# Depthwise convolution behind an attention layer: the first image's chunks transposed once and repeated through DRAM, the second image's repeated on ScalarE

## The chip, the cores and the metric

The kernel runs on 8 cores of one Trainium2 chip. Each core takes 2 of the 16 images and shares nothing with the others. The metric is the device time of the slowest core in microseconds (us). The kernel before was timed three times: 533.18, 533.51 and 534.43 us, median 533.51.

## The reference

For each image (384 channels, 32 x 32 positions, float32) the reference computes two layers with a residual each:

```python
x = x + _L0_conv_ref(_gn(x), qkv_w, proj_w, proj_b)          # attention: 12 heads of 32, 1024 tokens, softmax, projection
x = x + _L1_conv_ref(_gn(x), weight_coord, radius, weights)  # depthwise 11 x 11 convolution
# the kernel of channel c is a sum over 4 points p:  weights[c, p] * tent_p(dy, dx),
# tent_p = relu(1 - |offset from point p| / radius_p), the same for all channels
```

`_gn` is a group normalisation (32 groups, mean and variance over a group's 12 channels and all positions). Since the four tents are common to all channels, the convolution can be done as a matrix product in which positions and points are contracted: a matrix with a row for every pair of point and position and a column for every channel holds `weights[c, p] * normalised_x[c, position]`, and the tents are the other matrix.

## The kernel before, in words

Both layers of both images are one program. The attention is worked in 6 blocks (2 images x 3 groups of 4 heads), each of 16 steps; a step is 4 score matmuls (L1043), their exponentials on ScalarE (ACT, L1283), the sums of the exponentials over steps (L807, on GpSimd (POOL), in steps 84 to 95 on VectorE (DVE)), and the product with the values (`pv`, L1058, two steps at a time). Every few steps the sums go through a matmul for the softmax's denominators (`den`, L1070). Score matmuls for the row maxima (`smax`, L1022, read by L1539) run one block ahead and are done at about step 84. There are 96 steps in all.

The convolution of one image is worked in 24 chunks: 3 blocks of 128 channels, 8 chunks of 4 image rows each. For a chunk,

- `weigh` (L1226 on ACT, L1364 on POOL) writes the chunk's 128 positions four times, once for each point, each time with `weights * rstd` and `weights * shift` as scale and bias: 512 columns of `zw`;
- `turn` (L1091) transposes them on TensorE in four pieces of 128 x 128 into one PSUM bank (L1098);
- `turn_out` (L1306 on ACT, L1585 on DVE) copies the bank to SBUF (`z`, 128 rows of point and position, 4 x 128 columns);
- `conv` (L1101) multiplies: four pieces, each with `z` as weights and a slice of the tent matrix as the moving side, added up in a PSUM bank for a window of output rows (L1118). A chunk at an image's edge has fewer output rows: 9 for the first and last chunk of a block, 13 for their neighbours, 14 for the other four;
- `outputs` (L1596) adds a finished window to the layer's input on DVE, and the whole block is stored by SyncE (SP).

`schedule()` writes one list of jobs; every engine runs its own jobs in the order of that list. Inside the attention, the function `woven` places side jobs between score matmuls by due times in steps. In the kernel before, chunks 0 to 19 of the first image are woven into steps 82.5 to 96 (`CONV_FROM`, `CONV_BESIDE`); chunk 20 stands behind the attention; then come the second image's six projection tiles (`proj`, L1153), chunk 21, the statistics for the second image's normalisation (`gn`, L1081 to L1088, then `rstd` on POOL, `shift` and `norm_weights` on ACT), chunks 22 and 23, and all 24 chunks of the second image. A chunk is transposed two chunks ahead of its `conv`.

SP issues all DMAs of this part in the order of the list: for each half of a block the softmax's denominators go to DRAM (`den_rows`) and come back repeated over 128 partitions (`rden`, L959, a read whose pattern is 4 heads x 32 repeats x 512 numbers), `load_y` brings the second image's input (L931), and `store` writes results (L963). POOL multiplies by the denominators (`divide`, L1385), and ACT and POOL split the result into a high and a low part for the projection (`attn_hi` L1335, `attn_rest` L1420).

Of the kernel before, what the change touches and what calls it, by code (L numbers as in the profile page):

```python
# [12 lines left out]
P = 128  # L13
# [3 lines left out]
CT = C // P  # L17
# [71 lines left out]

def z_on_act(b, c):  # L90

    return Z_ON_ACT[b][c % 3] > 0


def z_count(b, c):

    return sum(z_on_act(b, c) == z_on_act(n // CHUNKS, n % CHUNKS) for n in range(CHUNKS * b + c + 1))
# [28 lines left out]
GN_LINKS = [5, 6]  # L126
# [21 lines left out]
def schedule():  # L148
# [21 lines left out]
    def norm_y(b):  # L170
        return group_norm(b, 1) + [("norm_weights", b)]

    def weigh_first(b):
        return [("weigh", b, c) for c in range(ZW_RING)]
# [4 lines left out]
    def turned(b, c):  # L179
        return [("turn", b, c), ("turn_out", b, c)]  # L180
# [4 lines left out]
    def conv(b, c):  # L185

        jobs = []
        if c == 0:
            jobs += turned(b, 0) + turned(b, 1)
        if c + 4 < CHUNKS:  # L190
            jobs += [("weigh", b, c + 4)]
        jobs += ended(b, c - 1)
        if c + 2 < CHUNKS:
            jobs += turned(b, c + 2)
        jobs += [("conv", b, c)]
        if c == CHUNKS - 1:
            jobs += ended(b, c)
        return jobs

# [130 lines left out]
    spread(start - 5, start, weigh_first(0))  # L330
    spread(start, LAST, [job for c in range(CONV_BESIDE) for job in conv(0, c)])
# [164 lines left out]
PE_COST = {"qk": .7, "v": .55, "proj": .72, "pv": .98, "den": .98, "turn": .5, "conv": 1.36, "max_rows": .2, "gn": .2}  # L496
ACT_COST = {"qk_hi": .5, "v_out": .4, "copy_acc": .5, "copy_den": .5, "weigh": 1, "norm_x": .5, "xn_hi": .5,
            "attn_hi": .5}
DVE_COST = {"qk_lo": .6, "proj_out": .7, "stats": .6, "turn_out": .6, "outputs": .6, "invert": .25}
READ_BY = {"qk_hi": "qk", "v_out": "v", "proj_out": "proj", "turn_out": "turn"}  # L500
READ_LAG = 0.18
ROWS_AHEAD = 13
PACK_FROM = 0.75
MAX_SLACK = 4
MAX_RATE = 4.12
# [13 lines left out]
MAX_EARLY = 5.05  # L519
PACK_EARLY = 1.4  # L520
WARM = (14, 5, 9)
QK_AHEAD = 3
QK_STEPS = {1: (1.0, 3.2), 2: (5.7, 12.5), 3: (22.8, 30.2), 4: (36.8, 42.5), 5: (55.2, 63.1)}
X_STATS = (0.3, 5.2)
X_NORM = (10.8, 22.0)
V_SECOND = (41.6, 51.0)
PROJ_STEPS = ((51.7, 54.7), (62.5, 65.5))
CONV_FROM = 82.5
CONV_BESIDE = 20
CONV_LAST = 21  # L530
CONV_NORM = 22
# [4 lines left out]
READ_OUT = {"qk_lo": "qk", "v_out": "v", "proj_out": "proj", "turn_out": "turn"}  # L536
# [87 lines left out]
def build(nc, x, out, wqkv, wproj, bproj, gavg, ident, convw, coord, radius, lin_x, band, lin_y, band_y):  # L624
    x_b = x.rearrange("b (p t) n -> b p t n", p=P)
    out_b = out.rearrange("b (p t) n -> b p t n", p=P)
    with ExitStack() as ctx:
# [6 lines left out]
        def sem(name):  # L634
# [10 lines left out]
        convw_s = sb("convw_s", [P, CT, POINTS])  # L645
# [32 lines left out]
        z = stage[:].rearrange("q a n -> q (a n)")[:, 0:Z_RING * ACROSS * P].rearrange(  # L678
            "q (r h c) -> q r h c", r=Z_RING, c=P).bitcast(F32)
# [24 lines left out]
        wscale = sb("wscale", [P, CT, POINTS])  # L704
        wshift = sb("wshift", [P, CT, POINTS])
# [72 lines left out]
        SMALL_LOADS = 9  # L778
# [79 lines left out]
        def wait_read(pe, tile):  # L858
# [41 lines left out]
        def _(sp):  # L900
# [8 lines left out]
            for dst, src in ((ident_s, ident), (bproj_s, bproj), (convw_s, convw), (coord_s, coord),  # L909
# [50 lines left out]

            def store(b, ct):
# [10 lines left out]
            parts = {"store_rows": store_rows, "den_out": spread_den, "den_back": repeat_den, "load_x": load_x, "load_y": load_y, "pack": pack,  # L972
# [689 lines left out]
```

## Time and profile before

| | |
|---|---|
| median of 3 runs | 533.51 us |
| the profiled execution | 533.33 us |
| its span on the slowest core (core 3) | 531.5 us |
| TensorE matmuls | 513.4 us busy, 97% |
| VectorE, ScalarE, GpSimd | 374.4, 310.4, 395.1 us busy |
| DMA | 35.08 MB, mean 66 GB/s |

The span is the time from the first to the last instruction on core 3; 1.8 us of the execution lie outside it. A matmul's end in the trace is modelled: the matmuls overlap, so a duration of 0.4 us can stand for 0.235 us of the engine's time. What a matmul costs is read from the chain of waits, where consecutive pieces of one engine are laid end to end.

### The profile page before, as it was taken

Reading aid. Unit: us, or ns where it says so; the run is one execution under the profiler, and the core shown is the slowest. Engines: PE = TensorE matmul, PEld = TensorE weight load, DVE = VectorE, ACT = ScalarE, POOL = GpSimd, SP = SyncE. Lnnn points to the kernel's source line nnn. Section 1 sums busy time; section 2 is a strip of 40 time slices with the busy share of each in tenths; the row PEclk is TensorE's granted clock in tenths of the full one; section 3 lists DMA queues with packets and bytes.
Section 4 is the critical chain, followed back from the end, with each engine's and each line's share of the span. In section 5 each row is a group of like instructions: output and inputs, shape, how many; then the busy total and the mean of one; then the engine's idle time right before and its main releaser. Section 6 shows DMA issues by size and latency. Waiting matters only on the chain.

```text
span 531.5 us, 8478 instructions; the slowest of 8 cores (528.3 to 531.5 us)
## 1 busy us (share of the span) xinstructions
PE 513.4 (97%) x2878; PEld 345.9 (65%) x2878; DVE 374.4 (70%) x631; ACT 310.4 (58%) x603; POOL 395.1 (74%) x310
## 2 busy tenths in 40 slices
PE   5979999999999999999999999999999999998997
PEld 5868655644565456677665666544467776787997
DVE  3689996676766777656587668777765678674654
ACT  2811665678665665667656645566877687406450
POOL 5510499989999789999997996799997454317560
PEclk9999999999999999999999999999999999998999
DMA  7381381015500253006070005410000101301111
GB/s 221 89 196 41 121 193 46 2 60 123 135 6 9 74 120 81 1 2 190 23 167 22 1 22 120 108 35 1 22 3 21 41 2 60 120 0 41 41 41 40
DMA packets 21027, 35.08 MB, mean 66 GB/s; under 512 B 7224, under 2 KB 9720, under 8 KB 20984
## 3 DMA queue, kind: packets, MB, share of 16 engines
q1 hardware_dynamic: 20840, 34.15, 24.4%
q10 hardware_dynamic: 144, 0.39, 0.4%
q8 instruction: 23, 0.38, 0.3%
q14 instruction: 20, 0.16, 0.1%
HBM read 12.23 MB, written 3.24 MB: 29 GB/s over the span
## 4 chain that ended last, share of the span: by engine, by line
PE 76%; DVE 9%; DMA 6%; SPq 4%; ACT 2%; issue 2%; POOL 1%; ACTq 0%; DVEq 0%; POOLq 0%
PE acc_o L1058 14%; PE side L1118 9%; PE side L1043 8%; PE side L1022 8%; DVE halfmax L1539 7%; PE side L1010 6%; PE score_t L1043 5%; PE score_t L1022 4%; PE acc_d L1070 4%; SPq L940 3%; PE side L1153 3%; PE score_t L1098 2%; DMA qp<-maxrow 2%; PE score_t L1153 2%; PE side L1098 2%
## 5 line engine op out<-in xcount | busy, mean ns | idle before, releaser
L1539 DVE TENSOR_REDUCE halfmax<-side 128x1 f32<-128x512 f32 x236 | 155.5, 682 | 57.7 <-PE side L1022 57.0
L807 POOL TENSOR_TENSOR probsum<-probsum,probs 128x1024 f32<-128x1024 f32 x72 | 170.4, 2433 | 0.0
L1283 ACT ACTIVATE probs<-side 128x512 f32<-128x512 f32 x232 | 132.0, 601 | 56.4 <-PE side L1043 54.5
L807 POOL TENSOR_TENSOR probsum<-probs 128x1024 f32<-128x1024 f32 x48 | 114.0, 2406 | 51.5 <-ACT probs L1283 51.5
L1022 PE MATMUL side<-kp,qp 96*128 96x512 f32 x236 | 96.1, 418 | 2.5 <-DMA qp<-stage 1.9
L1043 PE MATMUL side<-qp,kp 97*128 97x512 f32 x232 | 93.4, 410 | 0.8 <-DMA qp<-maxrow 0.4
L1539 DVE TENSOR_REDUCE halfmax<-score_t 128x1 f32<-128x512 f32 x121 | 80.8, 681 | 17.2 <-PE score_t L1022 17.1
L1058 PE MATMUL acc_o<-probs,v 128*32 128x512 f32 x768 | 92.3, 598 | 0.0
L1283 ACT ACTIVATE probs<-score_t 128x512 f32<-128x512 f32 x121 | 72.2, 601 | 33.4 <-PE score_t L1043 32.0
L1022 PEld LDWEIGHTS side<-kp,qp 96*128 96x128 f32 x236 | 44.4, 189 | 36.6 <-issue 19.6
L1118 PE MATMUL side<-tent,stage 128*128 128x182 f32 (+5 forms) x288 | 55.5, 337 | 0.0
L1043 PEld LDWEIGHTS side<-qp,kp 97*128 97x128 f32 x232 | 43.8, 189 | 14.2 <-DVE halfmax L1539 2.5
L1043 PE MATMUL score_t<-qp,kp 97*128 97x512 f32 x121 | 50.7, 419 | 1.5 <-DMA qp<-maxrow 0.9
L1118 PEld LDWEIGHTS side<-tent,stage 128*128 128x128 f32 x288 | 49.6, 195 | 3.6 <-issue 0.8
L1022 PE MATMUL score_t<-kp,qp 96*128 96x512 f32 x121 | 49.2, 415 | 1.0 <-DMA kp<-zw 0.8
L1058 PEld LDWEIGHTS acc_o<-probs,v 128*32 128x32 f32 x768 | 19.9, 109 | 44.4 <-issue 31.5
L1368 POOL TENSOR_TENSOR pool_carrier<-halfpow 128x1 f32<-128x1 f32 x48 | 12.5, 260 | 33.5 <-PE side L1098 17.2
L1022 PEld LDWEIGHTS score_t<-kp,qp 96*128 96x128 f32 x121 | 22.7, 189 | 15.6 <-issue 6.3
L1230 ACT ACTIVATE zw<-v,wshift,wscale 128x128 f32<-128x128 f32 x48 | 20.4, 484 | 16.0 <-PE score_t L1098 11.3
L1043 PEld LDWEIGHTS score_t<-qp,kp 97*128 97x128 f32 x121 | 22.9, 189 | 9.1 <-issue 2.1
L1070 PE MATMUL acc_d<-probsum,ones_s 128*32 128x512 f32 x208 | 27.1, 593 | 0.3 <-DVE probsum L807 0.3
L1539 DVE TENSOR_REDUCE halfmax<-acc_d 128x1 f32<-128x512 f32 x27 | 18.5, 685 | 8.7 <-PE acc_d L1022 8.7
(187 smaller groups left out, 784.0 us busy)
## 6 DMA issues: line engine op xcount, KB each, us to landing
qp<-stage SPq DMA_DIRECT2D x72, 128.0 KB, 2.4
kp<-zw SPq DMA_DIRECT2D x69, 128.0 KB, 2.4
rden<-den_rows SPq DMA_DIRECT2D x11, 256.0 KB
attn<-in_x SPq DMA_DIRECT2D x4, 512.0 KB, 4.5
y_first<-in_x SPq DMA_DIRECT2D x6, 256.0 KB, 5.9
y_first<-in_x SPq DMA_DIRECT2D x3, 512.0 KB, 6.8
out_y<-y_first SPq DMA_DIRECT2D x3, 512.0 KB, 2.7
v<-in_x SPq DMA_DIRECT2D x3, 512.0 KB, 5.6
```

The costliest lines, as they stand in the source:

```text
L807: e.tensor_tensor(total, before, probs[:, u % PROB_RING, heads, :], ALU.add).then_inc(done, 1)
L1010: mm = pe.matmul(ps[:], w[:, ct, col:col + P], xn[:, ct, q:q + QN], start=(ct == 0 and part == 0), stop=(ct == CT - 1 and part == 2))
L1022: pe.matmul(ps[:], qp[0:3 * D, s, t // MT, j, t % MT * P:(t % MT + 1) * P], kp[0:3 * D, s, j, keys * QN:(keys + 1) * QN], start=True, stop ...
L1043: pe.matmul(ps[:], kp[0:3 * D + 1, s, j, t * P:(t + 1) * P], qp[0:3 * D + 1, s, qc, j, :], start=True, stop=True).then_inc(st_full, 1)
L1058: mm = pe.matmul(acc_o[D * j:D * j + D, :], v[:, t, h * D:(h + 1) * D], probs[:, u % PROB_RING, j, :], start=(t == 0), stop=(t == KT - 1), ...
L1070: mm = pe.matmul(acc_d[D * j:D * j + D, :], ones_s[:], sums[SUM_HOMES[w]][:, j, :], start=(DEN_FIRST[w] % KT == 0), stop=(last % KT == KT ...
L1098: mm = pe.transpose(ps[:, at * P:(at + 1) * P], blocks[:, at], ident_s[:])
L1118: mm = pe.matmul(part, z[:, slot, h, :], tent[:, ys_in, xs_in], start=(first and h == 0), stop=(last and h == ACROSS - 1), skip_group_chec ...
L1153: mm = pe.matmul(ps[:], w[:, g, cols], at, start=(g == 0 and part == 0), stop=(g == GROUPS - 1 and part == 2))
L1230: act.activation(zw_p, rows, ACT.Identity, bias=shift_p, scale=scale).then_inc(act_weighed, 1)
L1283: act.activation(probs[:, u % PROB_RING, j, :], side[BANK["scores", u, j]][:], ACT.Exp, scale=SCALE).then_inc(exp_done, 1)
L1539: dve.tensor_reduce(halfmax[:, half, col, keys:keys + 1], side[BANK["smax", a, k]][:], AX.X, ALU.max).then_inc(smax_read, 1)
```

## The change

For the first image a chunk is no longer weighed before its transposition. ACT normalises its 128 positions once (`scale`), TensorE transposes that 128 x 128 piece once, DVE or ACT copies it from PSUM, and SP writes it to DRAM (`z_out`, 64 KB). SP then reads it back four times over into 128 partitions (`z_in`, 256 KB), which gives the rows of all four points. POOL multiplies these 512 columns by the points' weights (`weigh`), now along the free dimension, and `conv` follows. For the second image every chunk is "direct": ACT normalises it and repeats it four times in SBUF (`repeat`), TensorE transposes four pieces as before, and DVE multiplies by the weights while it reads the PSUM bank (`weigh_out`). The tents' rows are ordered anew (point slowest).

The list of jobs is changed with it: 15 chunks, 0 to 14, are woven into steps 85.5 to 96, each with `scale`, `turn`, `z_in` and `weigh` at 4.7, 3.7, 2.2 and 1.7 steps ahead of `conv` (`LEADS`); chunks 15 to 17 stand behind the attention, 18 behind the projection, 19 between the two halves of the normalisation's statistics, 20 to 23 behind them. Some due times and rates of the attention's own jobs change by small amounts.

```diff
@@ schedule
     def turned(b, c):
-        return [("turn", b, c), ("turn_out", b, c)]
+        if direct(b, c):
+            return [("repeat", b, c), ("turn", b, c), ("weigh_out", b, c)]
+        return [("turn", b, c), ("turn_out", b, c), ("z_out", b, c)]
...
+    place(start - 10, ("load_w",))
+    each = (LAST - start) / CONV_BESIDE
+    for n in range(CHUNKS):
+        at = start + min(n, CONV_BESIDE) * each + max(n - CONV_BESIDE, 0) * LATE_EACH
+        for name, lead in zip(("scale", "turn", "z_in", "weigh"), LEADS):
+            if at - lead < LAST + (TURN_LATE if name != "weigh" else 0):
+                for to in upto(name, n, 1):
+                    place(at - lead, *(turned(*to) if name == "turn" else [(name,) + to]))
...
+    first, rest = norm_y(1)[:2], norm_y(1)[2:]
+    order += first + conv_to(CONV_NORM + 1, 1) + rest + conv_to(CONV_NORM + 2, 1) + conv_to(CHUNKS * BATCHES, 2)
...
-MAX_RATE = 4.12
+MAX_RATE = 4.1
...
-CONV_FROM = 82.5
-CONV_BESIDE = 20
+CONV_FROM = 85.5
+CONV_BESIDE = 15
+LEADS = (4.7, 3.7, 2.2, 1.7)
@@ sync
+            def z_out(b, c):
+
+                sp.wait_ge(turned_ready[z_on_act(b, c)], z_count(b, c))
+                n = moved_count(b, c) % TURNED_RING
+                sp.dma_start(z_rows[CHUNKS * b + c].rearrange("q (h c) -> (q h) c", c=P), turned_z[n]).then_inc(z_written[n], 16)
+
+            def z_in(b, c):
+
+                n = moved_count(b, c)
+                sp.wait_ge(z_written[n % TURNED_RING], 16 * (n // TURNED_RING + 1))
+                if n >= SPREAD_RING:
+                    sp.wait_ge(z_weighed, n - SPREAD_RING + 1)
+                sp.dma_start(spread_z[n % SPREAD_RING],
+                             z_rows[CHUNKS * b + c].unsqueeze(0).to_broadcast([POINTS, P // POINTS, QN])).then_inc(z_landed[n % SPREAD_RING], 16)
@@ tensor, turn_chunk
-                for at in range(ACROSS):
-                    mm = pe.transpose(ps[:, at * P:(at + 1) * P], blocks[:, at], ident_s[:])
+                if direct(b, c):
+                    pe.wait_ge(copies_ready, direct_count(b, c) + 1)
+                    for h in range(ACROSS):
+                        mm = pe.transpose(ps[:, h * P:(h + 1) * P], copies[direct_count(b, c) % COPIES][:, h * P:(h + 1) * P], ident_s[:])
+                else:
+                    pe.wait_ge(scaled_ready, n + 1)
+                    mm = pe.transpose(ps[:, 0:P], rows, ident_s[:])
@@ gpsimd, weigh
-                for p in range(POOL_POINTS):
-                    rows, zw_p, scale, shift_p = weighed(b, c, p)
-                    pool.tensor_scalar(zw_p, rows, scale, shift_p, ALU.mult, ALU.add).then_inc(pool_weighed, 1)
+                pool.wait_ge(z_landed[n % SPREAD_RING], 16 * (n // SPREAD_RING + 1))
+                if CHUNKS * b + c >= Z_RING:
+                    pool.wait_ge(conv_full, CHUNKS * b + c - Z_RING + 1)
+                part = spread_z[n % SPREAD_RING].rearrange("q (h c) -> q h c", c=P)
+                pool.tensor_tensor(z[(CHUNKS * b + c) % Z_RING], part, convw_s[:, c // CHUNKS_CT].unsqueeze(1).to_broadcast([P, ACROSS, P]),
+                                   ALU.mult).then_inc(z_weighed, 1)
@@ vector
+            def weigh_out(b, c):
+
+                n = CHUNKS * b + c
+                dve.wait_ge(turned, turn_place(b, c) + 1)
+                dve.wait_ge(conv_full, n - Z_RING + 1)
+                dve.wait_ge(convw_loaded, 16)
+                part = side[BANK["turn", b, c]][:].rearrange("q (h c) -> q h c", c=P)
+                dve.tensor_tensor(z[n % Z_RING], part, convw_s[:, c // CHUNKS_CT].unsqueeze(1).to_broadcast([P, ACROSS, P]),
+                                  ALU.mult).then_inc(z_direct, 1)
```

SP's queue in steps 91 to 96 of the attention, before: the store of the first image's first block, the three DMAs of the last denominators that go this way (spread over partitions, to DRAM, back repeated), and the second block's store.

```order
L963 DMA out_y<-y_first 128x1024 [waits out_ready]
L952 DMA den_flat<-rden 128x1x16 [waits den_copied]
L957 DMA den_rows<-den_flat 128x16 [waits den_inverted]
L959 DMA rden<-den_rows 128x1x512 [waits den_gathered]
L963 DMA out_y<-y_first 128x1024 [waits out_ready]
```

The same place now; `z_rows<-zw` is `z_out`, `spread_home<-z_rows` is `z_in`, and the four `z_in` are those of chunks 12 to 15.

```order
L1042 DMA out_y<-y_first 128x1024 [waits out_ready]
L1029 DMA z_rows<-zw 128x128 [waits turned_by_act]
L1037 DMA spread_home<-z_rows 128x1x512 [waits z_weighed,z_written0]
L1029 DMA z_rows<-zw 128x128 [waits turned_by_dve]
L1037 DMA spread_home<-z_rows 128x1x512 [waits z_weighed,z_written1]
L1015 DMA den_rows<-den_flat 128x16 [waits den_inverted]
L1017 DMA rden<-den_rows 128x1x512 [waits den_gathered]
L1029 DMA z_rows<-zw 128x128 [waits turned_by_dve]
L1037 DMA spread_home<-z_rows 128x1x512 [waits z_weighed,z_written2]
L1029 DMA z_rows<-zw 128x128 [waits turned_by_act]
L1037 DMA spread_home<-z_rows 128x1x512 [waits z_weighed,z_written3]
```

Every `z_in` stands behind the `z_out` of the chunk two further on, and the store and the denominators' DMAs now stand between those of the chunks.

TensorE's queue behind the projection, before, from the last projection matmul: four transposes and chunk 21, the statistics, chunks 22 and 23, twelve transposes for the second image's chunks 0 to 2, and its chunk 0.

```order
L1153 MATMUL side<-w_lo,wproj_hi 128x512
L1098 MATMUL score_t<-ident_s,zw 128x128 x4
L1118 MATMUL side<-tent,stage 128x14x13
...
L1081 MATMUL score_t<-mv,gavg_s 128x3
L1086 MATMUL side<-mv,gavg_s 128x3
L1088 MATMUL side<-dev,gavg_s 128x3
...
L1098 MATMUL score_t<-ident_s,zw 128x128 x8
L1098 MATMUL side<-ident_s,zw 128x128 x4
```

The same place now: chunk 18, the first half of the statistics, chunk 19, the second half, chunks 20 to 22, and the transposes of the second image's chunk 0.

```order
L1204 MATMUL side<-tent,stage 128x14x13
L1160 MATMUL score_t<-mv,gavg_s 128x3
L1204 MATMUL side<-tent,stage 128x14x13
...
L1165 MATMUL side<-mv,gavg_s 128x3
L1167 MATMUL side<-dev,gavg_s 128x3
L1204 MATMUL side<-tent,stage 128x14x13
...
L1204 MATMUL side<-tent,stage 128x13x13
L1204 MATMUL side<-tent,stage 128x13x18 x2
L1204 MATMUL side<-tent,stage 128x13x13
L1178 MATMUL score_t<-ident_s,spread_home 128x128 x4
```

One chunk has moved between the statistics' halves, and the second image's first transposes have moved behind three more chunks.

POOL's queue from the last two denominators on, now: `weigh` of chunks 17 and 18, the low part and the division for the projection, `weigh` of chunks 19 and 20, the normalisation's `rstd`, `weigh` of chunks 21 to 23.

```order
L1466 TENSOR_TENSOR stage<-spread_home 128x512 x2
L1516 TENSOR_TENSOR w_lo<-attn,w_hi 128x512
L1481 TENSOR_TENSOR attn<-attn,rden 128x512
L1516 TENSOR_TENSOR w_lo<-attn,w_hi 128x512
L1466 TENSOR_TENSOR stage<-spread_home 128x512 x2
L1453 TENSOR_SCALAR gvar<-gvar 128x1
L1455 TENSOR_TENSOR rstd<-gvar,halfpow 128x1
L1466 TENSOR_TENSOR stage<-spread_home 128x512 x3
```

Before, the low part stood behind the `weigh` of chunk 23, which needed no DMA, and nothing of the first image stood behind `rstd`.

## Rows read from the trace of the kernel before

**Rows 1.** The page: busy time of TensorE, and its granted clock in 40 slices.
```profile
PE 513.4 (97%) x2878; PEld 345.9 (65%) x2878; DVE 374.4 (70%) x631; ACT 310.4 (58%) x603; POOL 395.1 (74%) x310
PEclk9999999999999999999999999999999999998999
```
**Rows 2.** The page: the chain that ended last, share of the span by engine.
```profile
PE 76%; DVE 9%; DMA 6%; SPq 4%; ACT 2%; issue 2%; POOL 1%; ACTq 0%; DVEq 0%; POOLq 0%
```
**Rows 3.** Stretches: width, busy of PE, PEld, DVE, ACT, POOL; clock, DMA, GB/s.
```profile
80.00:390.00 310.00, 307.28 (x1678) 181.55 (x1677) 219.79 (x376) 200.69 (x380) 288.83 (x145) 1.00 0.24 59
...
400.00:420.00 20.00, 20.00 (x134) 14.07 (x133) 13.22 (x17) 13.50 (x29) 13.20 (x26) 1.00 0.05 15
...
480.00:490.00 10.00, 8.47 (x50) 7.83 (x49) 3.69 (x7) 7.17 (x19) 8.70 (x25) 0.83 0.13 54
```
**Rows 4.** The chain in order of time, 413 to 422 us: start, us, what.
```profile
413.13 0.86 PE acc_d L1070 x8
...
414.42 0.44 PE score_t L1098 x4
414.86 0.23 PE score_t L1043
415.09 1.50 PE side L1118 x8
...
420.03 0.99 PE side L1118 x8
...
421.26 1.85 PE acc_o L1058 x16
```
**Rows 5.** PE in order of time, 398 to 401 us: a lone transpose.
```profile
398.76 1.56 PE L1118 MATMUL side<-tent,stage 128*128 128x169 f32 x8
400.16 0.27 PE L1031 MATMUL side<-ident_s,negmax 128*16 128x128 f32 x1
...
400.60 1.92 PE L1058 MATMUL acc_o<-probs,v 128*32 128x512 f32 x16
```
**Rows 6.** PE in order of time, 478 to 483 us: the second image's statistics.
```profile
478.06 0.35 PE L1081 MATMUL score_t<-mv,gavg_s 128*128 128x3 f32 x2
...
479.06 0.38 PE L1088 MATMUL side<-dev,gavg_s 128*128 128x3 f32 x2 [0.42 <-ACT dev L1205]
...
482.70 0.63 PE L1098 MATMUL score_t<-ident_s,zw 128*128 128x128 f32 x4 [0.76 <-POOL zw L1371]
```
**Rows 7.** The chain in order of time: the projection's end, the third chunk after.
```profile
476.01 0.44 PE score_t L1098 x4
...
489.82 0.44 PE score_t L1098 x4
```
**Rows 8.** POOL in order of time: a division that waited for `rden`, and `rstd`.
```profile
411.43 1.28 POOL L1385 TENSOR_TENSOR attn<-attn,rden 128x512 f32<-128x512 f32 x1 [0.76 <-DMA rden<-den_rows]
...
480.05 0.57 POOL L1362 TENSOR_TENSOR rstd<-gvar,halfpow 128x1 f32<-128x1 f32 x1
```
**Rows 9.** Groups by line: count, busy us, mean ns, idle before.
```profile
L1571 DVE TENSOR_TENSOR zw<-side,zw 128x512 fp32r<-128x512 f32 x11 | 7.5, 685 | 3.4 <-ACT zw L1258 3.4
L1605 DVE TENSOR_TENSOR v<-side,v 128x448 f32<-128x448 f32 (+1 forms) x9 | 5.5, 614 | 6.2 <-PE side L1118 6.2
L1188 ACT CAST xn_hi<-attn 128x512 fp32r<-128x512 f32 x6 | 3.8, 631 | 1.3 <-issue 1.3
```
**Rows 10.** SP in order of time: the issue of that `rden`.
```profile
406.60 0.54 SPq L959 DMA_DIRECT2D rden<-den_rows  x1
```
**Rows 11.** Stretches: that `rden` on its way, and a 512 KB store.
```profile
409.50:410.00 0.50, 0.50 (x5) 0.48 (x4) 0.50 (x1) 0.50 (x2) 0.50 (x3) 1.00 0.26 102
...
422.50:423.00 0.50, 0.50 (x8) 0.00 (x0) 0.00 (x0) 0.00 (x0) 0.00 (x0) 1.00 0.96 393
...
423.50:424.00 0.50, 0.50 (x6) 0.50 (x5) 0.00 (x0) 0.50 (x2) 0.00 (x0) 1.00 0.55 221
```
**Rows 12.** DMA issues by line: count, KB each, median us to landing.
```profile
den_rows<-den_flat SPq DMA_DIRECT2D x11, 8.0 KB, 1.4
```

More of the change, by code:

```diff
@@ L87, in window_of, with direct, turn_place, moved_count @@
     return next(w for w, window in enumerate(WINDOWS) if row in window[2])
+def direct(b, c):
+    return b == BATCHES - 1 and c in DIRECT
+def turn_place(b, c):
+    order = sorted(range(CHUNKS), key=lambda n: (n - (DIRECT_AHEAD if direct(b, n) else TURN_AHEAD), n))
+    return CHUNKS * b + order.index(c)
+def moved_count(b, c):
+    return sum(not direct(n // CHUNKS, n % CHUNKS) for n in range(CHUNKS * b + c))
+def direct_count(b, c):
+    return sum(direct(n // CHUNKS, n % CHUNKS) for n in range(CHUNKS * b + c))
 def z_on_act(b, c):
@@ L95, in z_count @@
 def z_count(b, c):
-    return sum(z_on_act(b, c) == z_on_act(n // CHUNKS, n % CHUNKS) for n in range(CHUNKS * b + c + 1))
+    return sum(z_on_act(b, c) == z_on_act(n // CHUNKS, n % CHUNKS) and not direct(n // CHUNKS, n % CHUNKS)
+               for n in range(CHUNKS * b + c + 1))
 def window_bank(b, ct, w):
@@ L170, in norm_y, with upto, turns_until @@
     def norm_y(b):
-        return group_norm(b, 1) + [("norm_weights", b)]
-    def weigh_first(b):
-        return [("weigh", b, c) for c in range(ZW_RING)]
+        return group_norm(b, 1)
+    made = {"conv": CONV_BESIDE, "scale": 0, "turn": 0, "z_in": 0, "weigh": 0}
+    def upto(name, chunk, images):
+        new = range(made[name], max(made[name], min(chunk + 1, CHUNKS * images)))
+        made[name] += len(new)
+        at = {turn_place(*divmod(n, CHUNKS)): divmod(n, CHUNKS) for n in range(BATCHES * CHUNKS)} if name in ("scale", "turn") else {}
+        return [at.get(n, divmod(n, CHUNKS)) for n in new]
+    def turns_until(n, images):
+        keys = [m - (DIRECT_AHEAD if direct(*divmod(m, CHUNKS)) else TURN_AHEAD) for m in range(CHUNKS * images)]
+        return sum(key <= n for key in keys) - 1
     def project(b, i):
@@ L179, in turned, with conv @@
     def turned(b, c):
-        return [("turn", b, c), ("turn_out", b, c)]
+        if direct(b, c):
+            return [("repeat", b, c), ("turn", b, c), ("weigh_out", b, c)]
+        return [("turn", b, c), ("turn_out", b, c), ("z_out", b, c)]
     def values(b, t):
         return [("v", b, t, ct) for ct in range(CT)] + [("v_out", b, t)]
[L185 to L194, printed above, removed]
+    def conv(b, c, images):
+        n = CHUNKS * b + c
+        jobs = ended(b, c - 1)
+        last = turns_until(n, images)
+        for at in upto("turn", last, images):
+            jobs += [("scale",) + to for to in upto("scale", turn_place(*at) + 1, images)]
+            jobs += turned(*at)
+        jobs += [("z_in",) + at for at in upto("z_in", n + IN_AHEAD, images) if not direct(*at)]
+        jobs += [("weigh",) + at for at in upto("weigh", n + WEIGH_AHEAD, images) if not direct(*at)]
         jobs += [("conv", b, c)]
@@ L198, in conv, with conv_to @@
         return jobs
+    def conv_to(end, images):
+        return [job for at in upto("conv", end - 1, images) for job in conv(*at, images)]
     def ended(b, c):
@@ L329, in schedule @@
     start = CONV_FROM
-    spread(start - 5, start, weigh_first(0))
-    spread(start, LAST, [job for c in range(CONV_BESIDE) for job in conv(0, c)])
+    place(start - 10, ("load_w",))
[6 more added lines that the diff above has]
+                    place(at - lead, *(turned(*to) if name == "turn" else [(name,) + to]))
+        if n < CONV_BESIDE:
+            place(at, *ended(0, n - 1), ("conv", 0, n))
     for x in range(HALVES):
@@ L1117, in conv @@
                     part = out_rows[:, lo - top:end - top, left:right]
-                    mm = pe.matmul(part, z[:, slot, h, :], tent[:, ys_in, xs_in], start=(first and h == 0),
+                    mm = pe.matmul(part, z[slot][:, h], tent[:, ys_in, xs_in], start=(first and h == 0),
                                    stop=(last and h == ACROSS - 1), skip_group_check=True)
-                if last:
-                    mm.then_inc(conv_full, 1)
+                mm.then_inc(conv_full, 1)
             def wait_window(b, ct, w):
```

213 lines of the change are left out of this document (119 added, 94 removed).

## The prediction

> **What bounds the kernel now.** I read the page's busy line first: TensorE has work for 97% of the span at full clock nearly throughout [rows 1]. The chain that ended last agrees, 76% of it is TensorE [rows 2]. The reader is to see that no other engine is near that, so a change is worth what it takes from TensorE's queue, less the new waits of that queue. Then by stretch, because the change lies behind 396 us alone: from 400 to 420 us, where chunks are woven into the attention, TensorE is busy for all of 20 us, DVE and POOL for 13 [rows 3]. One stretch differs, 480 to 490 us, with 1.5 us idle and the granted clock at 0.83: the second image's normalisation [rows 3]. Last, the prices in the chain: four transposes take 0.44 us, a score matmul 0.23, a middle chunk's `conv` 1.50, an edge chunk's 0.99 (its neighbour's, 13 rows, 1.40 by the same view, since the piece at 398.76 ends at 400.16), two steps of `pv` 1.85, `den` 0.86 [rows 4, 5].
>
> **Part 1, the first image's transposes.** 24 groups of four at 0.44 us become 24 single ones. In a group one costs 0.11. For a lone one the nearest row is that of the row maxima: from 400.16, where a `conv` ends, to 400.60, where `pv` begins, lie one lone transpose and one score matmul; 0.44 - 0.23 leaves 0.21 [rows 4, 5]. It has only 16 columns of weights, so I take the middle, 0.15: 24 x (0.44 - 0.15) = 7.0 us saved, between 5.5 and 7.9. TensorE being busy there, all of it would show.
>
> **Part 2, the second image's normalisation.** Before, from the statistics' matmul at 478.06 to 489.82, TensorE has this to do: the statistics, some 0.4 us, chunks 22 and 23 (1.40 + 0.99), four groups of transposes (1.76), the second image's chunks 0 and 1 (0.99 + 1.40), with the statistics at about 0.2 for each half, in all 6.9 us; it takes 11.8 [rows 4, 6, 7]. So 4.8 us go to waits and to the lower clock. After, chunk 19 lies between the statistics' halves and chunks 20 to 22 in front of the first new transpose. Two waits are left. The statistics come 2.05 us behind the projection's end (476.01 to 478.06), and one `conv` of 1.5 lies in front of them: 0.55. And POOL does `weigh` of chunk 21 behind `rstd`: 480.05 + 0.57 - 479.06 = 1.56 us after the second half's matmul begins, plus a POOL operation of 512 columns, 1.28 [rows 8], is 2.85, while TensorE has 0.2 + 1.5 of cover: 1.2. Gain 4.8 - 1.75 = 3.0 us; bounds 0 (the clock falls again and the waits are longer) and 4.8.
>
> **Part 3, the second image's chunks.** TensorE does the same 24 groups of transposes and 24 `conv`. New are, per chunk, a copy of 512 columns on ACT, 0.63 by a cast of that size in SBUF, a normalisation of 128 columns there, at most as much again, and `weigh_out` on DVE, 0.69 by a subtraction that reads PSUM [rows 9]. ACT's 1.26 and DVE's 0.69, with an output of 0.61 for three chunks in four [rows 9], fit the 1.94 us that a chunk costs TensorE. The transposes stand one chunk ahead instead of two; between them and their `conv` lie at least an edge `conv` and a group, 0.99 + 0.44 = 1.43, more than the 0.69 and, where an output stands in front on DVE, about as much as 0.69 + 0.61. I put it at 0; if hand-overs use up that cover, it is some 0.2 us at three block edges: 0 to 0.6.
>
> **Part 4, the way through DRAM.** This is new, and the trace has one row like it: `rden`, issued at 406.60 and awaited by POOL until 411.43, so 4.83 us to landing [rows 8, 10]. It is the same transfer in size and build, 256 KB, 128 rows of 2 KB read by a pattern whose first dimension is 4. While it runs, the DMA engines are 0.26 busy at 102 GB/s; a store of 512 KB has them at 0.96 and 393 GB/s [rows 11]. So `rden` runs on four engines of sixteen and takes 262 KB / 102 GB/s = 2.6 us of them. I take this for every `z_in`, and 0.2 us of the same engines for a `z_out` (64 KB on all sixteen is 4 KB each, and 102 GB/s on four is 26 each: 0.16): 2.8 us for a chunk.
>
> By the Trainium skill, "DMA: Bandwidth & Descriptors", section "Rules for kernel authors", an outermost dimension of size c below 16, such as "a leading zero-stride broadcast of c copies", confines a DMA to at most c engines; its section on why a DMA adds 16 to its semaphore says these are the lowest-numbered ones, so always the same. The row of `rden` agrees with four; that successive transfers share them is shown by no run here. By this rule `z_in` goes one after another as costed below; without it the sum is that of the first rival.
>
> What does TensorE give it in time? By the order, from the first `conv` to the last `den` lie 14 `conv` (four of 0.99 or 1.40 in each block's edges: 19.2 us), 41 score matmuls (9.6), six pairs of `pv` (11.1), three `den` (2.6) and 16 transposes (2.4): 44.9 us, 3.2 for a chunk. So 2.8 fits, with little to spare, and four places don't:
> - The start. Between the transpose behind which `z_in` of chunk 0 stands and its `conv` lie 13 score matmuls, a `pv` pair, a `den` and four transposes, 6.4 us; the way takes 4.83, `weigh` 1.3 [rows 8], the `z_out` ahead on SP 0.54 [rows 10] and the copy from PSUM some 0.35 (half of the 0.69 of four times the columns, an estimate): 7.0, 0.6 late. Chunk 1 follows 1.85 us later on TensorE and 2.8 on the DMA: 1.0 more. Together 1.6.
> - The denominators (2.6) and the 512 KB store (1.3, from 422.5 to about 423.8) [rows 11] come between chunks 12 and 15: 3.9 us on the same engines. A `z_in` stands 2.2 steps ahead, 3.1 chunks or 9.9 us, its way with `weigh` and a `z_out` ahead takes 6.7: 3.2 to spare, 0.7 late.
> - The end. From `conv` 13 to `conv` 17 TensorE needs 8.7 us (four `conv`, 1.50 + 1.40 + 2 x 0.99, the last `pv` pair and `den`, two score matmuls, five transposes), the DMA 4 x 2.8 = 11.2: 2.5 late.
> - The projection. The low part of its input now stands on POOL behind `weigh` of chunk 18, so one transfer (2.8), `weigh` and the split (1.3 each) behind the landing of chunk 17's; TensorE has 1.3 + 1.4 + 1.9 in that time: 0.8 late.
>
> Sum 5.6 us. Bounds: 0, if `z_in` doesn't hold to four engines; and 12.6, if a chunk takes 3.4 instead of 2.8, which is `rden`'s 4.83 less the 1.4 us that a small DMA of the same queue needs to land [rows 12]: 14 chunks late by 0.2 more and the four of the end by 0.6, 5.2, and the other three places by 0.6 each, 1.8: 12.6.
>
> **The sum.** 533.33 (the profiled execution) - 7.0 - 3.0 + 0 + 5.6 = 528.9 us. That execution lies 0.2 below the median of 533.51, which changes nothing. The small changes of due times and rates in the attention ahead of 396 us I cost at 0: the same work in nearly the same order on an engine with 2.7 us of idle time in the 310 us from 80 to 390 us [rows 3], so at most half of that either way.
>
> **Rivals.**
> - *The transfers stay hidden.* If two `z_in` run side by side on different engines, or sixteen serve one, part 4 is near 0 (on sixteen engines a `z_in` takes 262 KB / 393 GB/s = 0.67 us): 533.3 - 10.0 = 523.3. For it: the DMA engines are 0.05 busy in this stretch [rows 3]. Against it: the same pattern did not spread when it had the engines to itself [rows 11].
> - *The four engines become the bound: slower than before.* The place is the whole stretch from the first `conv` to the projection: from 3.2 us for a chunk on, the transfers and no longer the matmuls set TensorE's pace. At 3.4 part 4 is 12.6: 533.3 - 10.0 + 12.6 = 535.9; it decides from 3.3 on. For it: 2.8 of 3.2 is close. Against it: the rate of 26 GB/s for each of four engines is the store's 393 / 16 = 25, so the reads of few rows cost nothing extra.
> - *An even trade.* At 3.3 us for a chunk part 4 is 5.6 + 14 x 0.1 + 4 x 0.5 + 3 x 0.5 = 10.5: 533.8. For and against it speaks the same, and that it needs a narrow band.
>
> **How the numbers follow.** The forecast's case, 525 to 532, has 0.53; hidden transfers 0.20; the slower case 0.16; the even trade 0.11. About 0.2% (1.07 us) is what a measurement can tell from no change. So faster 0.53 + 0.20 = 0.73, within it 0.11, slower 0.16. The likeliest case's own range is 525.5 to 532; to leave out no more than two in ten it must reach halfway into both others: 523.0 to 534.8.
>
> **What would show it.** TensorE's rows for the first image's transposes: 24 pieces, adding 0.11 to 0.21 each. Between 400 and 455 us the DMA's share stands at about 0.25 for long stretches, `z_in` lands 5 to 8 us after its issue rather than 4.8, and TensorE waits for POOL's `weigh` 3 to 7 us in all, most at chunks 0, 1, 12 to 17, and less than 1.5 for the low part. Behind the projection it waits about 0.5 us for the statistics and 1.2 for chunk 21, and the second image's first chunk runs at once. I am wrong if the waits for `weigh` stay under 2 us (then four engines are no limit), if they pass 9, if the second image's chunks take longer than before, or if the part ahead of 390 us moves by more than 1.5.

## The result: slower, where the prediction had it faster

| | kernel before | kernel after |
|---|---|---|
| median, us | 533.97 (533.18 to 535.68, 4 runs) | 546.49 (544.59 to 547.78, 4 runs) |
| profiled execution, us | 533.33 | 547.78 |
| span on its slowest core, us | 531.5 (core 3) | 545.9 (core 5) |

The ratio is 1.0227, 95% interval 1.0186 to 1.0268. The prediction was 528.9 us with a range up to 534.8: wrong in sign and by 17.6 us. The second rival (the four engines become the bound) had the side and the place, but not the price or the way. Where a ratio is turned into us below, it is multiplied by 533.97 (the changed kernel then stands at 546.1), and ratios leave disturbed runs out.

### The profile page after: what moved, and what is told of

It is laid out like the page before. It is cut to its first block, busy times and chain, and to the rows that moved or that the text cites. A ratio compares the mean times of both kernels' runs of the same rounds, so it can differ in the third digit from the quotient of the medians.

```text
span 545.9 us, 8329 instructions; the slowest of 8 cores (540.0 to 545.9 us)
## 1 busy us (share of the span) xinstructions
PE 514.2 (94%) x2806; PEld 343.6 (63%) x2806; DVE 369.3 (68%) x631; ACT 303.8 (56%) x575; POOL 374.5 (69%) x190
## 4 chain that ended last, share of the span: by engine, by line
PE 63%; DMA 9%; issue 8%; SPq 7%; DVE 7%; POOL 4%; ACT 1%; POOLq 0%; ACTq 0%
PE acc_o L1137 12%; PE side L1101 8%; PE side L1122 7%; SPq L998 5%; PE side L1089 5%; DVE halfmax L1635 5%; PE side L1204 5%; PE score_t L1101 4%; POOL stage L1466 4%; PE score_t L1122 3%; PE acc_d L1149 3%; PE score_t L1238 2%; PE side L1238 2%; DMA den_rows<-den_flat 2%; DMA qp<-maxrow 2%
## 5 line engine op out<-in xcount | busy, mean ns | idle before, releaser
L1377 ACT ACTIVATE probs<-side 128x512 f32<-128x512 f32 x224 | 128.7, 601 | 56.0 <-PE side L1122 54.1
L1635 DVE TENSOR_REDUCE halfmax<-score_t 128x1 f32<-128x512 f32 x127 | 85.2, 681 | 28.2 <-PE score_t L1101 28.1
L1122 PE MATMUL side<-qp,kp 97*128 97x512 f32 x224 | 90.8, 414 | 0.4 <-DMA qp<-maxrow 0.3
L1204 PE MATMUL side<-tent,stage 128*128 128x182 f32 (+5 forms) x288 | 61.6, 363 | 11.6 <-POOL stage L1466 8.5
L1466 POOL TENSOR_TENSOR stage<-spread_home 128x512 f32<-128x512 f32 x24 | 34.9, 1457 | 47.0 <-DMA spread_home<-z_rows 47.0
L1204 PEld LDWEIGHTS side<-tent,stage 128*128 128x128 f32 x288 | 53.1, 211 | 18.7 <-POOL stage L1466 11.0
L1101 PE MATMUL score_t<-kp,qp 96*128 96x512 f32 x127 | 52.5, 419 | 1.3 <-DMA kp<-zw 0.9
L1101 PEld LDWEIGHTS score_t<-kp,qp 96*128 96x128 f32 x127 | 23.8, 188 | 20.9 <-issue 9.8
L1377 ACT ACTIVATE probs<-acc_d 128x512 f32<-128x512 f32 x38 | 22.8, 601 | 11.5 <-PE acc_d L1122 9.4
L879 DVE TENSOR_TENSOR probsum<-probsum,probs 128x1024 f32<-128x1024 f32 x16 | 22.2, 1413 | 10.0 <-ACT probs L1377 9.9
```

What stands on the lines that cost most here:

```text
L879: e.tensor_tensor(total, before, probs[:, u % PROB_RING, heads, :], ALU.add).then_inc(done, 1)
L1101: pe.matmul(ps[:], qp[0:3 * D, s, t // MT, j, t % MT * P:(t % MT + 1) * P], kp[0:3 * D, s, j, keys * QN:(keys + 1) * QN], start=True, stop ...
L1122: pe.matmul(ps[:], kp[0:3 * D + 1, s, j, t * P:(t + 1) * P], qp[0:3 * D + 1, s, qc, j, :], start=True, stop=True).then_inc(st_full, 1)
L1204: mm = pe.matmul(part, z[slot][:, h], tent[:, ys_in, xs_in], start=(first and h == 0), stop=(last and h == ACROSS - 1), skip_group_check=True)
L1377: act.activation(probs[:, u % PROB_RING, j, :], side[BANK["scores", u, j]][:], ACT.Exp, scale=SCALE).then_inc(exp_done, 1)
L1466: pool.tensor_tensor(z[(CHUNKS * b + c) % Z_RING], part, convw_s[:, c // CHUNKS_CT].unsqueeze(1).to_broadcast([P, ACROSS, P]), ALU.mult).t ...
```

## The profile after

The page of the kernel after: busy time, granted clock in 40 slices, chain by engine.

```profile
PE 514.2 (94%) x2806; PEld 343.6 (63%) x2806; DVE 369.3 (68%) x631; ACT 303.8 (56%) x575; POOL 374.5 (69%) x190
...
PEclk9999999999999999999999999999987989799999
...
PE 63%; DMA 9%; issue 8%; SPq 7%; DVE 7%; POOL 4%; ACT 1%; POOLq 0%; ACTq 0%
```

Against [rows 1, 2]: TensorE has 72 instructions fewer (three fewer transposes for each of 24 chunks), yet its share of the chain falls from 76% to 63%, and DMA, SyncE and GpSimd hold 20% of it instead of 11%. The clock shows dents in slices 30 to 35. By stretch (columns as in [rows 3]):

```profile
400.00:410.00 10.00, 6.97 (x37) 5.16 (x39) 3.82 (x6) 5.46 (x11) 3.30 (x2) 0.83 0.24 71
410.00:420.00 10.00, 7.02 (x36) 4.51 (x25) 3.20 (x4) 2.61 (x5) 3.71 (x3) 0.74 0.27 102
420.00:430.00 10.00, 10.00 (x56) 7.44 (x55) 5.70 (x7) 7.02 (x16) 4.49 (x4) 0.92 0.27 90
430.00:440.00 10.00, 10.00 (x68) 6.92 (x67) 8.61 (x10) 8.00 (x18) 7.01 (x4) 1.00 0.33 103
440.00:450.00 10.00, 7.77 (x38) 5.10 (x37) 6.24 (x9) 3.88 (x7) 4.42 (x4) 0.83 0.35 126
450.00:460.00 10.00, 9.47 (x60) 5.60 (x62) 7.00 (x10) 7.02 (x15) 2.78 (x2) 1.00 0.24 77
460.00:470.00 10.00, 5.05 (x34) 2.82 (x26) 1.60 (x3) 0.79 (x2) 4.70 (x4) 0.97 0.46 144
470.00:480.00 10.00, 8.37 (x33) 7.36 (x34) 4.43 (x11) 2.09 (x5) 5.34 (x5) 0.69 0.73 216
```

TensorE's busy time (second number) is 10.00 where it never waits. What is missing from 400 to 480 us adds to 15.35 us; before it was 0.33 from 400 to 470, and 0.54 from 470 to 480. Busy time multiplied by the missing share of the clock (6.97 x 0.17, 7.02 x 0.26 and so on) adds another 7.9 us, an estimate, since it spreads a stretch's clock evenly over it. Before 390 us next to nothing has moved: 378.12 us busy, against 377.31.

The waits, in us in all, times and the longest, 395 to 490 us:

```profile
POOL stage L1466 <- DMA spread_home<-z_rows: 47.0, 21, 8.6
...
ACT rden L1398 <- POOL attn L1481: 9.1, 1, 9.1
```

L1466 is `weigh`: GpSimd waited 47 us for `z_in`. Its rows at the two worst places (start, duration, then the idle time ahead and what ended it):

```profile
401.40 2.04 POOL L1466 TENSOR_TENSOR stage<-spread_home 128x512 f32<-128x512 f32 x1 [2.55 <-DMA spread_home<-z_rows]
404.15 1.27 POOL L1466 TENSOR_TENSOR stage<-spread_home 128x512 f32<-128x512 f32 x1 [0.71 <-DMA spread_home<-z_rows]
413.82 1.86 POOL L1466 TENSOR_TENSOR stage<-spread_home 128x512 f32<-128x512 f32 x1 [8.41 <-DMA spread_home<-z_rows]
...
452.25 1.37 POOL L1466 TENSOR_TENSOR stage<-spread_home 128x512 f32<-128x512 f32 x1 [0.85 <-DMA spread_home<-z_rows]
462.25 1.26 POOL L1466 TENSOR_TENSOR stage<-spread_home 128x512 f32<-128x512 f32 x1 [8.63 <-DMA spread_home<-z_rows]
465.00 1.27 POOL L1466 TENSOR_TENSOR stage<-spread_home 128x512 f32<-128x512 f32 x1 [1.48 <-DMA spread_home<-z_rows]
```

In a stretch without disturbance a chunk's data come 2.8 us after the other's (462.25 to 465.00), as the prediction had it. But from chunk 1 to chunk 2 they come 9.7 us apart (404.15 to 413.82), and 10.0 at 452.25 to 462.25. What SyncE does in those gaps:

```profile
394.77 0.32 SPq L1029 DMA_DIRECT2D z_rows<-zw  x1
395.13 0.54 SPq L1037 DMA_DIRECT2D spread_home<-z_rows  x1
...
396.39 0.53 SPq L1037 DMA_DIRECT2D spread_home<-z_rows  x1
...
398.00 0.43 SPq L1015 DMA_DIRECT2D den_rows<-den_flat  x1
404.40 0.52 SPq L1017 DMA_DIRECT2D rden<-den_rows  x1
404.97 0.53 SPq L1037 DMA_DIRECT2D spread_home<-z_rows  x1
...
444.90 0.54 SPq L1015 DMA_DIRECT2D den_rows<-den_flat  x1
452.36 0.52 SPq L1017 DMA_DIRECT2D rden<-den_rows  x1
```

`den_rows` is the 8 KB write of the denominators, and the `rden` that reads it back may not be issued before it has landed. SyncE works strictly in order, so from 398.43 to 404.40 it stood still, and with it the `z_in` of chunk 2, whose data had been sent off to DRAM at 394.77. The write landed at 404.4, just when the `z_in` of chunk 1 ahead of it did (`weigh` at 404.15): 6.4 us after its issue began, against 1.4 [rows 12]. At 444.90 the same: it landed 7.5 us later, with the `z_in` whose `weigh` starts at 452.25. And while SyncE waits, nothing new is sent to the engines (share of the DMA engines and GB/s are the last two columns):

```profile
399.50:400.00 0.50, 0.50 (x3) 0.37 (x4) 0.27 (x1) 0.03 (x1) 0.00 (x0) 1.00 0.26 102
404.00:404.50 0.50, 0.50 (x6) 0.50 (x6) 0.00 (x0) 0.00 (x0) 0.35 (x1) 1.00 0.00 0
405.50:406.00 0.50, 0.50 (x3) 0.46 (x2) 0.01 (x1) 0.50 (x2) 0.00 (x0) 0.50 0.00 0
411.50:412.00 0.50, 0.50 (x5) 0.30 (x2) 0.00 (x0) 0.00 (x0) 0.00 (x0) 1.00 0.26 102
```

0.26 and 102 GB/s are [rows 11]'s four engines of sixteen. At 404.00, when both `z_in` are in, the engines stand empty; `rden` and the next `z_in` then start from nothing. At 405.50, half a microsecond of full work for TensorE is done at half the clock. TensorE's waits (idle time in brackets):

```profile
403.54 1.34 PE L1204 MATMUL side<-tent,stage 128*128 128x117 f32 x8 [3.03 <-issue]
...
415.74 3.26 PE L1204 MATMUL side<-tent,stage 128*128 128x182 f32 x8 [2.98 <-POOL stage L1466]
...
444.88 2.75 PE L1204 MATMUL side<-tent,stage 128*128 128x182 f32 x8 [2.23 <-POOL stage L1466]
...
471.63 0.45 PE L1181 MATMUL score_t<-ident_s,zw 128*128 128x128 f32 x1 [4.06 <-ACT zw L1311]
```

3.0, 3.0 and 2.2 us of waiting stand ahead of three stretches at 1.2 GHz (a granted clock of 0.50); a middle chunk's `conv`, whose row lasts 1.66 to 1.76 us at full clock, lasts 3.26 and 2.75 there. The wait of 2.23 has no denominators ahead of it: the `z_in` of chunk 10 was issued at 436.28, and its `weigh` began 6.2 us later. The last row is the end of the attention: ScalarE's queue stood 9.1 us before the last denominators, because GpSimd's division stood behind three `weigh` that waited for `z_in`.

## Experiments

Two theories. **A, the four engines:** `z_in` runs on four engines, and all that shares them, the small write too, queues behind it. **B, the hold:** what costs is that SyncE waits in order for the small write; how many engines serve `z_in` does not matter. The first two runs take one of them away each.

**1. Points innermost.** The point is the fastest index of the 128 rows instead of the slowest; every transfer keeps its size and place. The tents' and weights' rows and ScalarE's copy follow the new order.

```diff
-  z_rows[CHUNKS * b + c].unsqueeze(0).to_broadcast([POINTS, P // POINTS, QN])
+  z_rows[CHUNKS * b + c].unsqueeze(1).to_broadcast([P // POINTS, POINTS, QN])
...
```

> The rows of the four points are ordered anew, point fastest instead of slowest, so that the read's first dimension is 32 instead of 4; the number, the size and the place of every transfer stay. Theory A (four engines): z_in runs on all sixteen engines, in 0.7 to 1.3 us instead of 2.8, lands about 3 us after its issue instead of 5 to 9, the DMA's share passes 0.5 while one runs, GpSimd's waits for z_in fall from 47 us to under 15 and TensorE has next to none for weigh: 522 to 527 us. Rival B (SyncE's queue is held by its own waits, whatever the engines): the 128 rows of 2 KB land no earlier than before, and the time falls by less than 3 us, to 543 to 547.

Measured: ratio 0.9907 (0.9873 to 0.9940), 529.0 us: 0.9% faster than before, 17.1 us faster than the changed kernel, 2 us short of A's range, and far from B's. GpSimd's waits for `z_in` fell to 24.5 us, not to the under 15 that A had. Stretches while a `z_in` runs, and SyncE's same two rows:

```profile
400.00:400.50 0.50, 0.50 (x5) 0.16 (x8) 0.50 (x1) 0.50 (x3) 0.50 (x1) 1.00 0.89 254
403.00:403.50 0.50, 0.50 (x5) 0.36 (x4) 0.28 (x1) 0.13 (x1) 0.48 (x1) 1.00 0.96 347
```

```profile
401.41 0.43 SPq L1015 DMA_DIRECT2D den_rows<-den_flat  x1
404.42 0.56 SPq L1017 DMA_DIRECT2D rden<-den_rows  x1
```

The share is 0.89 and 0.96 instead of 0.26, at 254 and 347 GB/s. The small write lands in 3.0 us, a `z_in` in 3.7 (median). The granted clock is 1.00 in every stretch from 390 to 520 us. From the second image's statistics to the end both kernels take 54.9 us, so ScalarE's copy in the new order costs nothing there. The order of two dimensions in one read was worth 17.1 us.

**2. No hold.** `z_in` stays on four engines. For the last two denominators that go through DRAM, SyncE reads rows of the input in their place, so it need not wait for the small write ahead of the read; it waits for it only before `den_flat` is written again.

```diff
+  if x > 0:
+      sp.wait_ge(den_gathered, 16 * x)
...
-  sp.wait_ge(den_gathered, 16 * (x + 1))
-  sp.dma_start(rden[:], den_rows.unsqueeze(1).to_broadcast([HG, D, QN])).then_inc(den_back, 16)
+  if x < HALVES - 3:
+      sp.wait_ge(den_gathered, 16 * (x + 1))
+  rows = den_rows if x < HALVES - 3 else x_b[0][0:HG, 0, 0:QN]
+  sp.dma_start(rden[:], rows.unsqueeze(1).to_broadcast([HG, D, QN])).then_inc(den_back, 16)
```

> For the last two denominators that go through DRAM, SyncE reads rows of the input back instead of the reciprocals just written, so it need not wait for the write (6.4 and 6.9 us in the changed kernel); every transfer is still issued, the divisor is wrong. Rival B (the hold): z_in of chunk 2 is issued some 5 us and that of chunk 15 some 6 us earlier, TensorE loses two of its three longest waits and the half-speed stretches behind them: 532 to 538 us. Theory A (four engines are the bound): the transfers still come 2.8 us apart, the gap of 9.7 us between the landings of chunks 1 and 2 shrinks to 5.4 (one rden and one z_in) and later waits take back most of it: 540 to 545 us.

Measured: ratio 1.0123 (1.0083 to 1.0163), 540.5 us, where A had it. `weigh` of chunks 1 and 2:

```profile
406.87 1.26 POOL L1470 TENSOR_TENSOR stage<-spread_home 128x512 f32<-128x512 f32 x1 [0.75 <-DMA spread_home<-z_rows]
412.30 1.29 POOL L1470 TENSOR_TENSOR stage<-spread_home 128x512 f32<-128x512 f32 x1 [4.17 <-DMA spread_home<-z_rows]
```

5.4 us apart instead of 9.7, one `rden` and one `z_in` of four engines. So the wait for the denominators' write is worth 5.6 of the 17.1 us, and it is itself a child of the four engines, since with sixteen the same wait is 3.0 us long. The other 11.5 need no such wait: transfers that are late, and the clock behind them. By stretches, reckoned as above, run 2 has 11.4 us of waits and 3.9 of clock from 400 to 480 us, run 1 has 2.9 and none from 400 to 470, so some 8.4 and 3.9 of difference (an estimate). The wait of TensorE at chunk 10 is there in run 2 too (2.24 us).

Run 2 leaves one hold in place: SyncE also waits for a chunk's own `z_out` before it issues its `z_in`. A `z_out` took 5.8 us to landing in the changed kernel (median) and 2.5 in run 1, and SyncE waited for these writes 10.9 us in the changed kernel, 4.6 in run 2 and 3.4 in run 1 (395 to 490 us). No run takes this wait away, so what it is worth is not shown.

**3. The denominators' read in four.** As 1, and `rden` is read in four DMAs of 32 rows.

```diff
-  sp.dma_start(rden[:], den_rows.unsqueeze(1).to_broadcast([HG, D, QN])).then_inc(den_back, 16)
+  for j in range(HG):
+      sp.dma_start(rden[j * D:(j + 1) * D, :], den_rows[j:j + 1].to_broadcast([D, QN])).then_inc(den_back, 16)
...
```

> As the run with the points innermost, and the denominators' read of 256 KB issued as four of 32 rows each, so that it too has a first dimension of 32. Theory A: each runs on all engines, GpSimd's division starts up to 2 us earlier, but SyncE needs 1.6 us more for the issues; TensorE waits for neither, so within 1.5 us of the run with the points innermost. If rden on four engines was what still delayed the end of the attention, it is 2 to 3 us faster than that.

Measured: ratio 0.9872 (0.9849 to 0.9896), 527.1 us: the best kernel of this study, faster than both. Its interval overlaps that of the first run, so the 1.9 us between them, which lie between the two expectations, are not told for certain. What is left of waits (TensorE, idle in brackets):

```profile
411.91 1.76 PE L1205 MATMUL side<-tent,stage 128*128 128x182 f32 x8 [0.51 <-POOL stage L1467]
...
436.41 1.74 PE L1205 MATMUL side<-tent,stage 128*128 128x182 f32 x8 [0.48 <-DVE y_first L1711]
...
448.62 1.06 PE L1150 MATMUL acc_d<-probsum,ones_s 128*32 128x512 f32 x8 [0.98 <-DVE probsum L879]
...
470.56 0.36 PE L1161 MATMUL score_t<-mv,gavg_s 128*128 128x3 f32 x2 [0.55 <-DVE mv L1576]
...
475.54 3.16 PE L1205 MATMUL side<-tent,stage 128*128 128x182 f32 x16 [0.85 <-POOL stage L1467]
```

In the attention one wait for `weigh` is left, and then VectorE's (the outputs `y_first`, the sums `probsum`) and the normalisation's two.

**4. All direct.** The first image goes the second's way.

```diff
 def direct(b, c):
-    return b == BATCHES - 1 and c in DIRECT
+    return c in DIRECT
...
-LEADS = (4.7, 3.7, 2.2, 1.7)
+LEADS = (2.2, 1.3)
...
-CONV_NORM = 19
+CONV_NORM = 22
```

> The first image's chunks go the second image's way too: repeated on ScalarE, four transposes, weighed on VectorE; nothing goes through DRAM, and the normalisation stands three chunks later. TensorE has the work of the kernel before. By the prediction's sum without parts 1 and 4, and with about half of part 2: 530 to 534 us. If the prediction's parts 2 or 3 are wrong (a normalisation that costs more, ScalarE or VectorE late under the attention), it is above 536.

Measured: ratio 1.0355 (1.0326 to 1.0383), 552.9 us: far above the 530 to 534, and above the 536 that stood for a wrong part 2 or 3, though for another reason. TensorE's longest wait, and ScalarE's rows behind it:

```profile
471.54 1.09 PE L1178 MATMUL side<-ident_s,spread_home 128*128 128x128 f32 x4 [5.12 <-ACT spread_home L1323]
```

```profile
469.88 0.62 ACT L1428 CAST w_hi<-attn 128x512 fp32r<-128x512 f32 x1 [5.79 <-POOL attn L1481]
...
470.80 0.60 ACT L1323 COPY spread_home<-zw 128x512 f32<-128x512 f32 x1
```

Ten chunks wait 0.2 to 1.9 us for ScalarE's copy or VectorE's weighing, and at the end of the attention the copy stands in ScalarE's queue behind a cast that waits 5.8 us for a division. It was meant to isolate parts 2 and 3 and does not, since the place of the chunks' jobs costs more than either. It suggests that the way through DRAM takes work from two engines that have no room for it there; the leads of the jobs were changed with it, so this is not shown.

**5. The normalisation unsplit.** The kernel of run 3, with the statistics in a row behind chunk 21.

```diff
-    first, rest = norm_y(1)[:2], norm_y(1)[2:]
-    order += first + conv_to(CONV_NORM + 1, 1) + rest + conv_to(CONV_NORM + 2, 1) + conv_to(CHUNKS * BATCHES, 2)
+    order += norm_y(1) + conv_to(CHUNKS * BATCHES, 2)
...
-CONV_NORM = 19
+CONV_NORM = 22
```

> The kernel of the third run (points innermost, denominators' read in four), with the normalisation of the second image put back as the kernel before has it: chunks 18 to 21 behind the projection, then both halves of the statistics in a row, chunks 22 and 23, and the second image's first transposes. If the prediction's part 2 has the right size (3.0 us, of which 1.4 to 1.75 us of waits are left after the change), it is 1.5 to 3.5 us slower than the third run: 529 to 531.5. If the place of the statistics is of no account, within 0.7 us of it.

Measured: ratio 0.9922 (0.9904 to 0.9939), 529.8 us, 2.7 us slower than run 3. TensorE's waits there:

```profile
477.89 0.38 PE L1167 MATMUL side<-dev,gavg_s 128*128 128x3 f32 x2 [0.42 <-ACT dev L1290]
...
481.33 0.63 PE L1178 MATMUL score_t<-ident_s,spread_home 128*128 128x128 f32 x4 [1.55 <-ACT spread_home L1323]
```

The second image's first transposes wait 1.55 us for the chain from the statistics to the copy, where before they waited for `weigh` [rows 6].

**6. The denominators' read later.** Run 3, with the wait and the read of `rden` behind the next `z_in`.

```diff
+    for x in (HALVES - 3, HALVES - 2):
+        at = order.index(("den_back", x))
+        at += next(n for n, job in enumerate(order[at:]) if job[0] == "z_in")
+        order.insert(at + 1, ("den_read", x))
...
```

> The kernel of the third run, with the denominators' read, and SyncE's wait for the write ahead of it, put behind the next z_in, for the two halves that stand among the chunks. Theory A with the hold as its consequence: z_in of chunk 2 goes out some 5 us earlier, TensorE's 0.5 us wait there goes, the divisions start 0.5 us later and nothing waits for them: 0.3 to 1 us faster than the third run, 527 to 527.9. If the hold still costs more than the trace shows, up to 2 us faster; if the late division delays the projection, up to 1.5 slower.

Measured: ratio 0.9877 (0.9856 to 0.9899), the same as run 3, where 0.3 to 1 us less was expected. TensorE's wait at chunk 2 is gone, but the gain did not reach the end:

```profile
449.86 1.06 PE L1159 MATMUL acc_d<-probsum,ones_s 128*32 128x512 f32 x8 [1.34 <-DVE probsum L883]
...
464.48 0.50 PE L1248 MATMUL score_t<-w_hi,wproj_hi 128*128 128x512 f32 x1 [1.51 <-DVE v L1688]
```

TensorE waits 1.34 us for VectorE's sums (0.98 in run 3) and 1.51 for `v` in the projection, where run 3 has none. With sixteen engines the hold is no longer the last to end.

**7. Four engines, the denominators' read on sixteen.** The changed kernel with run 3's read alone.

> The changed kernel with its z_in on four engines as it is, and only the denominators' read issued as four of 32 rows each, so that it leaves the four engines nearly free. Theory A: the four engines have 2.6 - 0.7 = 1.9 us less to do at each of the two places, the landings of chunks 1 and 2 lie about 7.5 us apart instead of 9.7: 541.5 to 544.5. If only SyncE's wait for the small write counts, it stays, and so does the time: 545.5 to 547.5.

Measured: ratio 1.0230 (1.0186 to 1.0273), 546.3 us: no gain. A's number missed, and the other one holds.

```profile
401.02 0.45 SPq L1015 DMA_DIRECT2D den_rows<-den_flat  x1
407.67 2.98 SPq L1018 DMA_DIRECT2D rden<-den_rows  x4
410.69 0.52 SPq L1038 DMA_DIRECT2D spread_home<-z_rows  x1
```

```profile
407.40 1.28 POOL L1467 TENSOR_TENSOR stage<-spread_home 128x512 f32<-128x512 f32 x1 [0.94 <-DMA spread_home<-z_rows]
416.42 2.30 POOL L1467 TENSOR_TENSOR stage<-spread_home 128x512 f32<-128x512 f32 x1 [7.74 <-DMA spread_home<-z_rows]
```

The wait for the small write stays (6.6 us), and SyncE needs 3.0 us for the four issues, so chunk 2 comes 9.0 us behind chunk 1. This does not show that the bytes of `rden` cost nothing: the `weigh` of chunk 2 began 5.7 us after the issue of its `z_in`, against 8.9 in the changed kernel (404.97 to 413.82), but the four issues put it off by 2.4 us more and took most of that back. What is shown of the denominators' price is run 2's 5.6 us for the wait.

## Why the prediction was wrong, step by step

- **Part 1 held.** At full clock a lone transpose and the score matmul behind it take 0.34 to 0.44 us, less 0.23 is 0.11 to 0.21 (0.15 forecast), 24 of them.
- **Part 2 held.** The waits left are 0.55 for the statistics and 0.84 for chunk 21 (0.55 and 1.2 forecast), at full clock; run 5 prices the part at 2.7 us (3.0).
- **Part 3 held.** From 500 to 530 us TensorE is busy without a gap.
- **Part 4 failed, at 5.6 us; the trace has 15.35 of waits and 7.9 of clock, 23.2.** With parts 1 and 2 as forecast and the waits of before (0.3) taken off, 533.3 - 10.0 + 23.2 - 0.3 = 546.2, against 547.8 for this execution. Its waits for `weigh` alone, 10.7 us, passed the 9 that was named as a sign of being wrong. The rate of 2.8 us a chunk was right. Wrong was what was made of it:
  - *"The denominators (2.6) and the 512 KB store ... come between chunks 12 and 15 ... 0.7 late."* They were counted as bytes. They are a write, a wait and a read in SyncE's queue, and the write lands only with the `z_in` ahead of it: 9.7 and 10.0 us lay between two landings there. And the sum left out that an earlier pair of such DMAs stands between chunks 1 and 2: there TensorE lost 3.0 us and its clock. The Trainium skill says in "DMA: Bandwidth & Descriptors", section "Two DMAs through the same engine are not ordered", that descriptors of one queue of an engine start in order; the landings at 404.4 and 452.4 agree.
  - *"The start ... 1.6."* It was 3.03: the first `z_in` took 6.3 us to `weigh` instead of 4.83, and that `weigh` 2.04 instead of 1.3.
  - *"The end ... 2.5"* and *"the projection ... 0.8".* From 460 to 480 us it was 6.6. The 2.5 counted the transfers; the second hold came on top, and the late `weigh` held GpSimd's division, that ScalarE, and that the transposes.
  - *The clock* was in part 2's bounds and not in part 4's, though 1.6 and 2.5 us of waiting were forecast there.
- **The bound of 12.6 failed** because only the rate was varied. A queue that is worked in order has a second price: how long its head waits. Nothing bounded that.
- **The slower rival** was said to decide "from 3.3 on". It decided at 2.8.
- **The forecast of hidden transfers,** 523.3, is not reached by run 3 (527.1): its waits from 400 to 460 us, 2.9 us against 0.33 before, make most of the difference; the 0.3 of part 2 and about 0.9 more are left.

The rule that was weighed ahead, on a read whose leading dimension repeats (the Trainium skill, "DMA: Bandwidth & Descriptors", "Rules for kernel authors"), is borne out by run 1: leading 4, a share of 0.26; leading 32, up to 0.96. What stays open is how the 11.5 us behind run 2 split between late transfers, SyncE's waits for the chunks' own writes and the clock: no run changed one alone.

## What to carry to other kernels

Read the first dimension of a DMA that repeats data before its size: with the repetition inside, the same bytes went over nearly all engines here (a share of up to 0.96 instead of 0.26). When transfers are added to a queue that is worked in order, list every wait in that queue, and price it with the new transfers ahead of what it waits for; here a small write that took 1.4 us before took 6.4 and 7.5. And price a wait on TensorE's path with its clock.

## What the runs showed of the hardware that was not expected

- An 8 KB write took 1.4 us in the median before, 3.0 behind two `z_in` on sixteen engines, and 6.4 and 7.5 behind `z_in` on four. A `z_out` of 64 KB took 5.8 us beside `z_in` on four engines and 2.5 beside those on sixteen (medians).
- With waits of 3.0, 3.0, 2.2 and 4.1 us of TensorE came 3 to 7 us each at half its clock. In run 2 a wait of 2.1 us (to 466.70) was followed by half the clock, and waits of 2.2 and 2.7 us (to 443.55 and 450.71) were not. So the length of a wait alone does not tell.
- `weigh` on GpSimd takes 1.27 us, but 1.9 to 2.3 at six places between 401 and 450 us of the kernel after; why, no run tells.
